# Retention in chunks of 64 tokens, with fp32 scores on eight tiles of the array

## The chip, the cores and the metric

The kernel runs on all 8 cores of one Trainium2 chip. Each core does two of the sixteen batch items on its own, and no core waits for another. The metric is the device time of the slowest core in microseconds (us). The kernel before takes 86.1 us (median of 3 runs, 86.08 to 87.23).

## The reference, cut to what matters

x is (16, 256, 128), D = 128. One block computes `x + retention(xn) + ffn(xn)` with xn the layer norm of x.

```
retention(xn):                       # 16 heads of 8, T = 256
    q, k, v = xn @ Wq.T, xn @ Wk.T, xn @ Wv.T
    attn[h,i,j] = (q_i . k_j) * gamma_h ** (i - j) / sqrt(8)   for i >= j, else 0
    y = attn @ v
    yn = (y - mean) / sqrt(var + eps)      # per item and head, over all tokens
    return (yn * gn_weight + gn_bias) @ Wo.T
ffn(z):                              # two rounds, 8 experts, F = 256
    zn = rmsnorm(z)
    combine = top 2 of 4 groups, best of 2 experts in each, as weights (token, expert)
    z = z + sum_e combine[:, e] * (silu(zn @ w1[e].T) @ w2[e].T)
```

## The kernel before

A core holds its 512 tokens as four tiles of 128. The feed-forward part is the skeleton: two rounds `r`, each a walk over 16 steps `s`, one per half expert. At a step the PE makes the hidden layer for all 512 tokens (`expert_up`, L434: three fp32r matmuls of 512 columns, high and low parts, into the banks `up`), ACT applies silu (`hidden`, L661), and at given steps the PE multiplies back (`expert_down`, L476: eight fp32 matmuls of 128 columns, each two records in the trace) and DVE adds the weighted result into `z` or `total` (`weigh`, L783). The first two steps are done in halves of the tokens (`half_up`), because between the rounds `z` is normalised, transposed (`norm_transpose`, L405) and split into `zhi` and `zlo` by ACT and DVE. A round ends with `ending` (L488), the last two experts tile by tile.

Everything else is fitted in by hand. Tables `PE_AT`, `ACT_AT`, `DVE_AT` and `POOL_AT` say at which (round, step) each piece of the router and the retention is issued on each engine, and `others` on each engine issues what is due. Every engine executes strictly in that order and waits on semaphores.

Retention goes as follows. `ret_proj` (L510) makes q and k, transposed, for all tokens. ACT and DVE split them into high and low fp32r parts (`ret_parts_high`, `ret_parts_low`); SyncE writes these to DRAM and reads them back in another layout (`store_queries`, `store_keys`, `load_queries_keys`, L354 to L378), into `kstack` (96 rows: four heads, eight places, three copies) and the block-diagonal `qblk`. One matmul of 96 rows and 512 columns then gives the scores of four heads of a tile of 128 keys against 128 queries (`ret_score`, L533); there are eight for an item, in the two banks `score`. DVE multiplies each by the decay mask, 128x512 (`ret_mask`, L913), into `A`. `ret_av` (L552) multiplies with the values, 16 matmuls on the four 32-column tiles of the array for a tile of tokens. The second tile of tokens also gets what the first one left as a state: `ret_kv` (L517) makes k and v by token, `ret_k0` and `ret_state` build the state, and `ret_earlier` (L548) adds it with one full-array matmul. Then come the group norm (`ret_stats` on DVE, small operations on POOL, `ret_head_mean`, `ret_norm`) and `ret_out` (L573). Item 0 is scored at the end of round 0, item 1 during round 1; the values of item 0 are multiplied between the rounds.

Of the kernel before, what the change touches and what calls it, by code (L numbers as in the profile page):

```python
# [32 lines left out]
GH = 4  # L33
G = H // GH
COPIES = 3
HROWS = COPIES * DH
ROWS = GH * HROWS
# [18 lines left out]
GN_OPS = 13  # L56
V_COPIES = 3

QUERY_PARTS = (1, 1, 0)
KEY_PARTS = (2, 3, 2)  # L60
# [8 lines left out]
    "down": ((0, 6), (0, 7), (0, 9), (0, 10), (0, 13), (0, 14),  # L69
             (1, 7), (1, 8), (1, 10), (1, 11), (1, 13), (1, 15)),  # L70
    "score": ((0, 12), (0, 12), (0, 13), (0, 13), (0, 14), (0, 14), (0, 15), (0, 15),
              (0, K + 1), (0, K + 1), (1, 4), (1, 4), (1, 7), (1, 7), (1, 8), (1, 8)),
    "values": ((0, K), (0, K), (1, 10), (1, 10)),
    "head_mean": ((1, 3), (1, 12)),
    "output": ((1, 8), (1, 15)),
# [4 lines left out]
    "parts": ((0, 2), (0, 3)),  # L80
    "values": ((0, 4), (0, 5)),
    "mean": ((1, 3), (1, 12)),
    "norm": ((1, 6), (1, 14)),
# [5 lines left out]
    "parts": ((0, 2), (0, 2)),  # L89
    "keys": ((0, 4), (0, 5)),  # L90
    "state": ((0, 6), (0, 7)),
    "moments": ((0, K + 1), (1, 10)),
    "attention": ((1, 8), (1, 15)),
}
POOL_AT = {
    "moments": ((0, K + 1), (1, 10)),
    "total": (1, 4),
    "affine": ((1, 3), (1, 12)),
# [10 lines left out]
for _table, _items in ((HEAD, (("ident", P), ("minus_half", TI), ("earlier", NG * NG), ("wins_needed", NG),  # L109
                               ("router", NR), ("norm_w", 1), ("gn_w", 1), ("gn_b", 1))),  # L110
                       (TAIL, (("kdecay_tok", P), ("qdecay", P), ("headmask", P), ("headmean", P)))):
# [5 lines left out]
NTAIL = TAIL["headmean"][1]  # L117


def query_rows():  # L120


    import numpy as np

    h, d, g = np.meshgrid(np.arange(GH), np.arange(DH), np.arange(G), indexing="ij")
    return (g * GH + h).reshape(-1), d.reshape(-1)

# [12 lines left out]
def tail_constants():  # L140


    import numpy as np

    gamma = 1.0 - 2.0 ** (-5.0 - np.arange(H))
    qhead, _ = query_rows()
    vhead = np.arange(P) // DH
    ahead = np.arange(P)[None, :] - np.arange(P)[:, None]
    decay = np.where(ahead[:, None, :] >= 0, gamma[None, :, None] ** np.maximum(ahead, 0)[:, None, :], 0.0)
    same = (vhead[:, None] == vhead[None, :]).astype(float)  # L150
    small = {
        "kdecay_tok": gamma[qhead][None, :] ** -np.arange(P)[:, None].astype(float),
        "qdecay": gamma[qhead][:, None] ** np.arange(P, T)[None, :] / np.sqrt(DH),
        "headmask": (qhead[:, None] == vhead[None, :]).astype(float),
        "headmean": same / DH,
    }
    return (np.concatenate([small[n] for n in TAIL], 1).astype(np.float32),
            (decay / np.sqrt(DH)).reshape(P, H * P).astype(np.float32))
# [31 lines left out]
def program(nc, x, head, w_proj, w1, w2, tail, decay, out):  # L190
    qk_dram = nc.dram_tensor("query_key_parts", (BC, 2, GH, DH, COPIES, G, T), F32, kind="Internal").ap()

    with ExitStack() as ctx:
# [20 lines left out]
        decay_sb = sb("decay_sb", [P, G, GH * P])  # L214
# [35 lines left out]
        parts = sb("parts", [P, 4, ITEM], F32R)  # L250
        kstack = sb("kstack", [ROWS, BC, G, T], F32R)
        qblk = sb("qblk", [ROWS, GH, BC, G, T], F32R)
        q1 = sb("q1", [P, BC, P])
        vpad = sb("vpad", [P, BC, TB, G, GH, GH, DH])
        v0 = sb("v0", [P, BC, P])
        k0 = sb("k0", [P, BC, P])
        state = sb("state", [P, BC, P])
        A = sb("A", [P, TB, G, GH, P])
        gst = sb("gst", [P, 6])
        gsq = sb("gsq", [P, 4])  # L260
        gmv = sb("gmv", [P, 2])
        ghm = sb("ghm", [P, 2])
        gv = sb("gv", [P, 7])
# [7 lines left out]
        kv_bank = (yy, mix)  # L271

# [46 lines left out]
        s_parts_hi = sem("s_parts_hi")  # L319
        s_parts_lo = sem("s_parts_lo")  # L320
        s_q1 = sem("s_q1")
        s_parts_stored = [sem(f"s_parts_stored_{b}") for b in range(BC)]
        s_stack = [sem(f"s_stack_{b}") for b in range(BC)]
# [4 lines left out]
        s_state_sb = sem("s_state_sb")  # L328
        s_score = sem("s_score")
# [9 lines left out]
        s_zero_q = sem("s_zero_q")  # L339
# [9 lines left out]
        def _(sp):  # L349
# [4 lines left out]
            def store_queries(b):  # L354
                sp.wait_ge(s_parts_hi, 1)
                sp.wait_ge(s_parts_lo, 1)
                for c, q in enumerate(QUERY_PARTS):
                    sp.dma_start(qk_dram[b, 0].rearrange("h d c g n -> (h d) c g n")[:, c],  # L358
                                 parts[:, q, b * T:(b + 1) * T].bitcast(F32)).then_inc(s_parts_stored[b], 16)

            def store_keys(b):
                sp.wait_ge(s_parts_hi, 2)
                sp.wait_ge(s_parts_lo, 2)
                for c, k in enumerate(KEY_PARTS):
                    sp.dma_start(qk_dram[b, 1].rearrange("h d c g n -> (h d) c g n")[:, c],  # L365
                                 parts[:, k, b * T:(b + 1) * T].bitcast(F32)).then_inc(s_parts_stored[b], 16)

            def load_queries_keys(b):
                sp.wait_ge(s_parts_stored[b], 2 * 16 * COPIES)
                if b == 0:  # L370
                    sp.wait_ge(s_zero_q, 3)
                for h in range(GH):
                    sp.dma_start(qblk[HROWS * h:HROWS * (h + 1), h, b].rearrange("p g n -> p (g n)").bitcast(F32),  # L373
                                 qk_dram[b, 0, h].rearrange("d c g n -> (d c) (g n)"))\
                        .then_inc(s_stack[b], 16)
                sp.dma_start(kstack[:, b].rearrange("p g n -> p (g n)").bitcast(F32),
                             qk_dram[b, 1].rearrange("h d c g n -> (h d c) (g n)"))\
                    .then_inc(s_stack[b], 16)  # L378

# [10 lines left out]
            sp.dma_start(decay_sb[:], decay.rearrange("p (g n) -> p g n", g=G)).then_inc(s_decay, 16)  # L390
            store_queries(0)
            store_keys(0)
            store_queries(1)
            load_queries_keys(0)
            store_keys(1)
            load_queries_keys(1)
# [7 lines left out]
        def _(pe):  # L404
            def norm_transpose(r, n):  # L405

                if r > 0 and n == 1:
                    pe.wait_ge(s_acc, acc_of(r - 1, LAST, 2))
# [79 lines left out]
            def ending(r, half):  # L488
# [6 lines left out]
                else:  # L495

                    pe.wait_ge(s_A, TB * G * (r + 1) - 1)
# [19 lines left out]
            def ret_kv(b):  # L517

                if b == 1:
                    pe.wait_ge(s_logit_sb, 1)  # L520
                o, first = kv_bank[b], b * T
                pe.matmul(o[:, 0:2 * P], xT[:, first:first + P], wproj[:, 1:3, :].rearrange("p a n -> p (a n)"),
                          start=True, stop=True, skip_group_check=True)
                pe.matmul(o[:, 2 * P:3 * P], xT[:, first + P:first + T], wproj[:, 2, :], start=True, stop=True,
                          skip_group_check=True).then_inc(s_kv, 1)

            def ret_state(b):
                pe.wait_ge(s_k0, b + 1)
                pe.wait_ge(s_v, V_COPIES * (b + 1))
                pe.matmul(kv_bank[b][:, 3 * P:4 * P], k0[:, b, :], v0[:, b, :], start=True, stop=True)\  # L530
                    .then_inc(s_state, 1)

            def ret_score(b, n):  # L533
                g, t = n // TB, n % TB
                toks = slice(t * P, (t + 1) * P)
                if n == 0:
                    pe.wait_ge(s_stack[b], 16 * (GH + 1))
                    if b == 0:
                        pe.wait_ge(s_parts_lo, 2)
                        pe.wait_ge(s_q1, BC)  # L540
                    else:

                        pe.wait_ge(s_acc, acc_of(0, LAST - 1, TI - 1))
                wait(pe, s_A, b * TB * G + n - 1)
                pe.matmul(score[n % 2][:, :], kstack[:, b, g, toks], qblk[:, :, b, g, toks], start=True, stop=True)\  # L545
                    .then_inc(s_score, 1)

            def ret_earlier(b):  # L548

                pe.matmul(yy[:, P:2 * P], state[:, b, :], q1[:, b, :], start=True, stop=False, skip_group_check=True)  # L550

            def ret_av(b, t):  # L552
                if t == 0:
                    pe.wait_ge(s_state_sb, BC)
                    wait(pe, s_yn, b)
                pe.wait_ge(s_A, b * TB * G + TB * (G - 1) + t + 1)
                for h in range(GH):
                    for g in range(G):
                        mm = pe.matmul(yy[32 * g:32 * g + 32, t * P:(t + 1) * P],  # L559
                                       vpad[:, b, t, g, h, :, :].rearrange("p a d -> p (a d)"),  # L560
# [550 lines left out]
```

## Time and profile before

| | |
|---|---|
| median of 3 runs | 86.1 us |
| the profiled execution | 86.33 us, span 84.7 us on its slowest core |
| spans of the 8 cores | 84.0 to 84.7 us, granted clock 0.998 to 1.0 |
| busy | PE 77.7, PEld 67.3, DVE 52.8, ACT 31.9, POOL 15.4 us |
| DMA | 7.55 MB, of it 3.0 MB for q and k to DRAM and back |

PE is the matmul side of TensorE and PEld its weight loads. A fp32 matmul stands as two records (passes), each with its own weight load. The recorded duration of a matmul is longer than the distance between the starts of two neighbours, because they are pipelined; what a matmul costs is read from that distance.

### The profile page before, as it was taken

The page shows a single profiled execution, that of the slowest core. Times are in us where ns is not written, and L with a number is a line of the kernel's source. Part 1 is how long each engine was busy: PE and PEld are TensorE (multiplying, and loading weights), DVE is VectorE, ACT ScalarE, POOL GpSimd, SP SyncE. Part 2 cuts the span into 40 slices and gives each one's busy share as a digit, 9 for nine tenths or more (in the row PEclk, how much of TensorE's full clock was granted, in tenths as well). Part 3 has the DMA queues.
Part 4 walks back from the last instruction along what each step waited for, and adds up shares of the span by engine and source line. Part 5 has one row for each costly group of instructions (what it writes and reads, how often), then busy time and mean ns, then how long its engine had stood idle before and what let it go on. Part 6 is the DMA issues. An engine that isn't in the chain of part 4 may idle for free.

```text
span 84.7 us, 2055 instructions; the slowest of 8 cores (84.0 to 84.7 us)
## 1 busy us (share of the span) xinstructions
PE 77.7 (92%) x602; PEld 67.3 (79%) x602; DVE 52.8 (62%) x184; ACT 31.9 (38%) x67; POOL 15.4 (18%) x38
## 2 busy tenths in 40 slices
PE   2999998999999979994999999999999999999970
PEld 2999875589989948892797859769899789989960
DVE  2998866988660456479887448775859521450890
ACT  3924379895223253022011225865205002525000
POOL 5988000000000000000014104265000013340000
PEclk9999999999999999999999999999999999999999
DMA  0978999632567881750000000000000000000011
GB/s 0 185 177 311 298 365 325 240 117 80 187 199 93 197 251 57 155 162 12 0 0 0 8 0 0 0 0 0 0 12 0 0 0 0 8 4 0 0 58 66
DMA packets 4538, 7.55 MB, mean 89 GB/s; under 512 B 560, under 2 KB 2736, under 8 KB 4400
## 3 DMA queue, kind: packets, MB, share of 16 engines
q1 hardware_dynamic: 4384, 7.34, 30.7%
q8 instruction: 5, 0.08, 0.5%
q10 hardware_dynamic: 144, 0.09, 0.4%
q14 instruction: 5, 0.04, 0.2%
HBM read 5.59 MB, written 1.84 MB: 88 GB/s over the span
## 4 chain that ended last, share of the span: by engine, by line
PE 66%; SPq 10%; DVE 7%; DMA 6%; issue 6%; ACT 1%; DVEq 0%; ACTq 0%
PE down L471 10%; PE down L473 10%; PE up L604 7%; DMA kstack<-query_key_parts 6%; PE up L443 5%; PE score L545 5%; PE yy L559 5%; PE up L444 4%; PE up L445 4%; SPq L358 4%; SPq L365 4%; DVE total L798 2%; SPq L373 2%; PE up L459 2%; PE up L465 2%
## 5 line engine op out<-in xcount | busy, mean ns | idle before, releaser
L666 ACT ACTIVATE hf<-up 128x512 f32<-128x512 f32 x32 | 19.0, 600 | 32.3 <-PE up L445 29.3
L471 PE MATMUL down<-w2nat,hf 128*128 128x128 f32 x112 | 21.7, 275 | 0.0
L473 PE MATMUL down<-w2nat,hf 128*128 128x128 f32 x112 | 21.7, 275 | 0.0
L471 PEld LDWEIGHTS down<-w2nat,hf 128*128 128x128 f32 x112 | 17.9, 191 | 1.2 <-issue 0.2
L473 PEld LDWEIGHTS down<-w2nat,hf 128*128 128x128 f32 x112 | 17.0, 192 | 0.0
L798 DVE SCALAR_TENSOR_TENSOR total<-down,combine_tok,total 128x128 f32<-128x128 f32 x28 | 8.1, 344 | 9.9 <-PE down L473 9.8
L443 PE MATMUL up<-zhi,w1hi 128*128 128x512 f32 x28 | 12.8, 457 | 0.3
L798 DVE SCALAR_TENSOR_TENSOR z_more<-down,combine_tok,z_more 128x128 f32<-128x128 f32 x28 | 8.1, 344 | 7.8 <-PE down L473 7.6
L920 DVE TENSOR_TENSOR A<-score,decay_sb 128x512 f32<-128x512 f32 x16 | 10.2, 681 | 1.5 <-PE score L545 1.4
L445 PE MATMUL up<-zlo,w1hi 128*128 128x512 f32 x28 | 11.0, 394 | 0.0
L444 PE MATMUL up<-zhi,w1lo 128*128 128x512 f32 x28 | 11.0, 394 | 0.0
L1000 POOL TENSOR_TENSOR rstd<-ms,hd 128x2 f32<-128x2 f32 x2 | 1.5, 750 | 37.0 <-DVE squares_dve L775 37.0
L545 PE MATMUL score<-qblk,kstack 96*128 96x512 f32 x16 | 5.8, 435 | 1.9 <-DVE A L920 1.2
L604 PE MATMUL up<-zeros 128*128 128x256 f32 x30 | 6.0, 387 | 1.6 <-DVE zeros L960 1.6
L443 PEld LDWEIGHTS up<-zhi,w1hi 128*128 128x128 f32 x28 | 5.3, 190 | 2.5 <-issue 1.9
L604 PEld LDWEIGHTS up<-zeros 128*128 128x128 f32 x30 | 5.9, 299 | 1.6 <-issue 1.6
L445 PEld LDWEIGHTS up<-zlo,w1hi 128*128 128x128 f32 x28 | 5.3, 188 | 1.2
L444 PEld LDWEIGHTS up<-zhi,w1lo 128*128 128x128 f32 x28 | 5.3, 190 | 0.7 <-issue 0.2
L545 PEld LDWEIGHTS score<-qblk,kstack 96*128 96x128 f32 x16 | 2.6, 189 | 3.3 <-issue 3.2
L559 PE MATMUL yy<-A,vpad 128*32 128x128 f32 x128 | 4.3, 276 | 0.0
L559 PEld LDWEIGHTS yy<-A,vpad 128*32 128x32 f32 x128 | 3.2, 109 | 0.5
L1049 POOL MEMSET qblk<- 96x4096 f32 x1 | 3.5, 3508 | 0.4 <-POOLq L1066 0.4
(141 smaller groups left out, 104.7 us busy)
## 6 DMA issues: line engine op xcount, KB each, us to landing
query_key_parts<-parts SPq DMA_DIRECT2D x12, 128.0 KB, 3.0
w1nat<-w SPq DMA_DIRECT2D x4, 256.0 KB, 6.4
w2nat<-w SPq DMA_DIRECT2D x4, 256.0 KB, 7.8
decay_sb<-decay SPq DMA_DIRECT2D x1, 1024.0 KB, 10.0
qblk<-query_key_parts SPq DMA_DIRECT2D x8, 96.0 KB
kstack<-query_key_parts SPq DMA_DIRECT2D x2, 384.0 KB
xin<-x SPq DMA_DIRECT2D x1, 256.0 KB, 2.9
wproj<-w_proj SPq DMA_DIRECT2D x1, 256.0 KB, 6.0
```

The source lines that it names most:

```text
L443: pe.matmul(o, w1hi[:, k, :], zhi[:], start=True, stop=False)
L444: pe.matmul(o, w1lo[:, k, :], zhi[:], start=False, stop=False)
L445: pe.matmul(o, w1hi[:, k, :], zlo[:], start=False, stop=True).then_inc(s_up, 1)
L471: pe.matmul(o[:, toks], hf[:, FC * e, toks], w2nat[:, FC * e, :], start=True, stop=False, skip_group_check=True)
L473: return pe.matmul(o[:, toks], hf[:, FC * e + 1, toks], w2nat[:, FC * e + 1, :], start=False, stop=True, skip_group_check=True)
L545: pe.matmul(score[n % 2][:, :], kstack[:, b, g, toks], qblk[:, :, b, g, toks], start=True, stop=True)\
L559: mm = pe.matmul(yy[32 * g:32 * g + 32, t * P:(t + 1) * P], vpad[:, b, t, g, h, :, :].rearrange("p a d -> p (a d)"), A[:, t, g, h, :], sta ...
L604: pe.matmul(up[0][:, 0:T], zeros[:, 0:P], zeros[:], start=True, stop=True)
L666: act.activation(hf[:, k, :], up[n % 2][:, :], ACT.Silu).then_inc(s_h, 1)
L798: dve.scalar_tensor_tensor(out=dst, in0=src, scalar=combine[:, e // PG, e % PG, t:t + 1], in1=dst, op0=ALU.mult, op1=ALU.add).then_inc(s_a ...
L920: dve.tensor_tensor(A[:, t, g].rearrange("p h q -> p (h q)"), score[n % 2][:, :], decay_sb[:, g, :], ALU.mult).then_inc(s_A, 1)
L1049: pool.memset(qblk[:, 0:2].rearrange("p h b g n -> p (h b g n)").bitcast(F32), 0.0)
```

## The change

The retention is cut into chunks of 64 tokens, four an item, both items treated together.

- q and k stay fp32 in SBUF (`qT`, `kT`); the parts, the DRAM tensor, `kstack`, `qblk` and their memsets are gone. DVE makes four masked copies of q, 128x512 each (`ret_masked`, step (0, 3)), ahead of `ret_k0`.
- A score matmul takes 32 rows, 64 keys and 128 moving columns (two heads times 64 queries) in fp32, on one of eight tiles of the array (4 row groups by 2 column groups). There are 32 in a burst and two bursts, at (0, 8) and (0, 12), into four full banks (`score` 0 and 1, `mix`, `yy`).
- The masks are eight multiplications of 128x512 rather than sixteen, all in round 0.
- `ret_kv` computes each chunk on two column tiles. There are three states an item: three state matmuls of 64 columns, and `ret_state` on DVE does a copy, two additions and three masked spreads an item. On the PE, states, keys and scores are now issued ahead of the expert's `down` of the same step.
- `ret_av` does 16 matmuls of 64 columns for each chunk on the four column tiles, and ahead of the chunks 1 to 3 of an item one full-array matmul of 64 columns. It all stands between the rounds: item 0 before `norm_transpose(1, 0)`, item 1 after it.
- Group norm and output are done for both items at once, at the places that item 0 had. `down` moves by a step here and there, and in round 0 `x_transpose` goes ahead of the logits.

```diff
-            def ret_score(b, n):
-                pe.matmul(score[n % 2][:, :], kstack[:, b, g, toks], qblk[:, :, b, g, toks], start=True, stop=True)\
+            def ret_score(n):
+                if n == 0:
+                    pe.wait_ge(s_keys, 1)
+                    pe.wait_ge(s_qmask, 2 * QP)
+                    pe.wait_ge(s_state_sb, STATES * BC)
+                wait(pe, s_A, QUARTERS * n)
+                for place in range(BURST):
+                    toks = slice((BURST * n + place) * Q, (BURST * n + place + 1) * Q)
+                    for side in range(2):
+                        for quarter in range(QUARTERS):
+                            rows = slice(QROWS * quarter, QROWS * (quarter + 1))
+                            o = score_bank[quarter][Q * side:Q * (side + 1), place * P:(place + 1) * P]
+                            mm = pe.matmul(o, kT[rows, toks], qmask[rows, side::2, toks], start=True, stop=True,
+                                           tile_position=(QROWS * quarter, Q * side), skip_group_check=True)
+            def ret_av(b):
...
+                for c in range(C):
+                    o = yy[:, b * T + c * Q:b * T + (c + 1) * Q]
+                    if c > 0:
+                        pe.matmul(o, state[:, b, c - 1, :], q1[:, b, (c - 1) * Q:c * Q], start=True, stop=False,
+                                  skip_group_check=True)
+                    for pair in range(QP):
+                        for quarter in range(QUARTERS):
+                            mm = pe.matmul(o[QROWS * quarter:QROWS * (quarter + 1)],
+                                           vpad[:, b, c, quarter, pair].rearrange("p t s d -> p (t s d)"),
+                                           A[:, b, c, quarter, pair * Q:(pair + 1) * Q], start=(c == 0 and pair == 0),
+                                           stop=(pair == QP - 1), tile_position=(0, QROWS * quarter),
+                                           skip_group_check=True)
+            def ret_masked():
+                dve.wait_ge(s_queries, 1)
+                dve.wait_ge(s_tail, 16)
+                for n in range(2 * QP):
+                    dve.tensor_scalar(qmask[:, n, :], qT[:], tail_of("own")[:, n:n + 1], None, ALU.mult)\
+                        .then_inc(s_qmask, 1)
+                for b in range(BC):
+                    dve.tensor_tensor(q1[:, b, :], qT[:, b * T + Q:(b + 1) * T], tail_of("qdecay"), ALU.mult)\
+                        .then_inc(s_q1, 1)
```

## Rows read from the trace of the kernel before

**Rows 1.** The page: busy time of each engine, share of the span, instructions.
```profile
PE 77.7 (92%) x602; PEld 67.3 (79%) x602; DVE 52.8 (62%) x184; ACT 31.9 (38%) x67; POOL 15.4 (18%) x38
```
**Rows 2.** The chain of waits, by engine, and one piece of it (start, us).
```profile
PE 66%; SPq 10%; DVE 7%; DMA 6%; issue 6%; ACT 1%; DVEq 0%; ACTq 0%
62.30 0.47 PE score L545 x2
```
**Rows 3.** Stages: length, busy PE, PEld, DVE, ACT, POOL, granted clock, DMA share, GB/s.
```profile
18.42:23.83 5.41, 5.41 (x46) 5.14 (x44) 3.55 (x13) 2.39 (x7) 0.00 (x0) 1.00 0.47 155
23.83:44.80 20.97, 19.07 (x131) 16.63 (x129) 12.95 (x38) 5.19 (x10) 0.53 (x1) 1.00 0.45 108
44.80:51.84 7.04, 6.87 (x94) 5.30 (x93) 4.31 (x14) 2.21 (x6) 0.97 (x2) 1.00 0.01 2
51.84:82.15 30.31, 30.12 (x256) 26.57 (x255) 17.43 (x66) 10.23 (x22) 6.88 (x27) 1.00 0.01 2
```
**Rows 4.** Groups of the page: count, busy us, mean ns, idle before them.
```profile
L471 PE MATMUL down<-w2nat,hf 128*128 128x128 f32 x112 | 21.7, 275 | 0.0
L920 DVE TENSOR_TENSOR A<-score,decay_sb 128x512 f32<-128x512 f32 x16 | 10.2, 681 | 1.5 <-PE score L545 1.4
```
**Rows 5.** PE in order of time: start, us, instruction, and what its idle time waited for.
```profile
31.75 0.70 PE L545 MATMUL score<-qblk,kstack 96*128 96x512 f32 x2 [0.62 <-DMA kstack<-query_key_parts]
40.22 1.06 PE L545 MATMUL score<-qblk,kstack 96*128 96x512 f32 x2 [1.16 <-DVE A L920]
```
**Rows 6.** PE in order of time, around the first keys, values and state.
```profile
16.50 0.59 PE L522 MATMUL yy<-wproj,xT 128*128 128x256 f32 x2
...
17.07 0.48 PE L443 MATMUL up<-zhi,w1hi 128*128 128x512 f32 x1
...
20.98 0.39 PE L530 MATMUL yy<-v,k 128*128 128x128 f32 x2
...
23.83 0.48 PE L443 MATMUL up<-zhi,w1hi 128*128 128x512 f32 x1
```
**Rows 7.** PE in order of time, logits: matmuls of few columns behind full weight loads.
```profile
51.62 0.26 PE L428 MATMUL mix<-router_w,zhi 128*128 128x24 f32 x1
51.73 0.25 PE L430 MATMUL mix<-router_w,zlo 128*128 128x12 f32 x1
```
**Rows 8.** Line 559 alone: window, its length, busy PE (matmuls begun), busy PEld (loads begun), clock.
```profile
44.85:44.95 0.10, 0.05 (x4) 0.05 (x8) 1.00 0.00 0
44.85:45.10 0.25, 0.20 (x8) 0.20 (x12) 1.00 0.00 0
44.85:45.20 0.35, 0.30 (x12) 0.30 (x16) 1.00 0.00 0
44.85:45.60 0.75, 0.70 (x28) 0.70 (x32) 1.00 0.00 0
```
**Rows 9.** PE in order of time, the values of item 1.
```profile
66.32 1.08 PE L559 MATMUL yy<-A,vpad 128*32 128x128 f32 x32
...
67.33 0.49 PE L550 MATMUL yy<-q,state 128*128 128x128 f32 x2
67.75 1.08 PE L559 MATMUL yy<-A,vpad 128*32 128x128 f32 x32
68.76 0.50 PE L443 MATMUL up<-zhi,w1hi 128*128 128x512 f32 x1
```
**Rows 10.** DVE in order of time.
```profile
16.11 1.28 DVE L896 TENSOR_TENSOR parts<-score,parts 128x512 fp32r<-128x512 f32 x2
...
17.71 0.15 DVE L876 SCALAR_TENSOR_TENSOR rt<-rt 128x4 f32<-128x4 f32 x1
...
19.27 0.69 DVE L762 TENSOR_TENSOR w1lo<-w1nat,w1hi 128x512 fp32r<-128x512 f32 x1
```
**Rows 11.** Groups by form: count, busy us, mean ns, idle before them.
```profile
L781 DVE TENSOR_SCALAR zn<-z_more,rstd 128x128 f32<-128x128 f32 x4 | 1.0, 282 | 0.7 <-POOL rstd L1000 0.7
L906 DVE TENSOR_TENSOR k<-yy,tl 128x128 f32<-128x128 f32 x1 | 0.3, 283 | 0.0
```
**Rows 12.** PE in order of time, between the rounds.
```profile
46.32 0.50 PE L411 MATMUL mix<-hd,zn 128*128 128x128 f32 x2
46.75 1.08 PE L559 MATMUL yy<-A,vpad 128*32 128x128 f32 x32
47.76 0.39 PE L459 MATMUL up<-zhi,w1hi 128*128 128x256 f32 x1
...
48.79 0.38 PE L411 MATMUL down<-hd,zn 128*128 128x128 f32 x2
49.12 0.71 PE L545 MATMUL score<-qblk,kstack 96*128 96x512 f32 x2
```

More of the change, by code:

```diff
@@ L32 @@
 DH = D // H
[L33 to L37, printed above, removed]
+C = T // 64
+Q = T // C
+PAIRS = H // 2
+QUARTERS = 4
+QP = PAIRS // QUARTERS
+QROWS = P // QUARTERS
+STATES = C - 1
+BURST = 4
 ROUNDS = 2
@@ L68 @@
     "state": ((0, 6), (0, 7)),
[L69 to L75, printed above, removed]
+    "down": ((0, 6), (0, 7), (0, 9), (0, 11), (0, 13), (0, 14),
+             (1, 6), (1, 7), (1, 9), (1, 11), (1, 13), (1, 14)),
+    "score": ((0, 8), (0, 12)),
+    "head_mean": (1, 3),
+    "output": (1, 8),
 }
@@ L79 @@
     "tanh": ((0, 2), (1, 2)),
-    "parts": ((0, 2), (0, 3)),
+    "queries": (0, 2),
+    "keys": (0, 3),
     "values": ((0, 4), (0, 5)),
-    "mean": ((1, 3), (1, 12)),
-    "norm": ((1, 6), (1, 14)),
+    "mean": (1, 3),
+    "norm": ((1, 6), (1, 7)),
 }
@@ L520, in ret_kv @@
                     pe.wait_ge(s_logit_sb, 1)
[L521 to L525, printed above, removed]
+                o = kv_bank[b][:, :].rearrange("p (a c n) -> p a c n", a=2, c=C)
@@ L548, in ret_earlier @@
[L548 to L560, printed above, removed]
-                                       A[:, t, g, h, :], start=(t == 0 and h == 0), stop=(h == GH - 1),
-                                       tile_position=(0, 32 * g), skip_group_check=True)
-                mm.then_inc(s_av, 1)
@@ new lines, in ret_head_mean, with ret_out @@
+            def ret_head_mean():
+                pe.wait_ge(s_logit_sb, 2)
+                pe.wait_ge(s_gn, 7)
+                pe.matmul(mix[:, T:T + 2 * BC], tail_of("headmean"), ghm[:].rearrange("p a b -> p (a b)"), start=True,
+                          stop=True).then_inc(s_gn_ps, 1)
+            def ret_out():
+                pe.wait_ge(s_yn, BC)
+                for t in range(TI):
+                    mm = pe.matmul(mix[:, t * P:(t + 1) * P], ynT[:, t // TB, t % TB, :], wproj[:, 3, :], start=True,
+                                   stop=True, skip_group_check=True)
@@ L792, in weigh @@
                     dve.wait_ge(s_acc, acc_of(r, e - 1, t))
-                if r > 0 and t == 0:
-                    wait(dve, s_attn, sum(last_before(at) < e for at in DVE_AT["attention"]))
+                if r > 0 and t == 0 and last_before(DVE_AT["attention"]) < e:
+                    dve.wait_ge(s_attn, 1)
                 bank_of = {LAST: ending_bank.get((e, t)), LAST - 1: ending_bank.get((e, t // TB))}
@@ L942, in others @@
                     weights_low(g)
+                for b in due(DVE_AT["state"], (r, s)):
+                    ret_state(b)
+                for b in due(DVE_AT["keys"], (r, s)):
+                    ret_k0(b)
+                for n in due(PE_AT["score"], (r, s)):
+                    ret_mask(n)
                 for n in due(PE_AT["down"], (r, s)):
```

398 lines of the change are left out of this document (183 added, 215 removed).

## The prediction, made before the changed kernel ran

> **What bounds the kernel now.** I read the busy shares first: PE works 92% of the span, the next engine 62% [rows 1]. The chain of waits is PE for 66%, and its SPq and DMA shares are the round trip of q and k through DRAM [rows 2]; so I looked at whether PE really waits for that. By stages, PE is idle for 1.9 us of the 21 between its step 8 and the end of round 0 and for almost nothing elsewhere, at a granted clock of 1.00 throughout [rows 3]. Two waits make that up: 0.6 us for the reloaded keys and 1.2 us for the masks at the end of the round [rows 5]. Everything else that the change saves on DVE or DMA lies beside a busy PE. So I count PE's issue distances, stage by stage, and look for new waits.
>
> **Unit costs.** A full-array fp32 pass of 128 columns costs 0.11 us: 16 passes of `down` a call, each group 21.7 us for 112 with the other line's passes between [rows 4]. A pass of 12 or 24 columns costs 0.11 too, so the load of 128 weight columns is a floor of 0.11 a pass [rows 7]. An old score matmul costs 0.235 [rows 2]. On the four column tiles passes go in waves of four: 4, 8, 12 and 28 begun at 44.95, 45.10, 45.20 and 45.60, so a wave every 0.109 us, which is one pass of 128 columns; inside a wave the four begin within 0.05 us, and eight loads begin beside them [rows 8]. So all four tiles stream at once and the loads overlap. Switching has a price: eight waves from 66.32 end at 67.22, the next load begins at 67.33, its two passes end by 67.66, and the tiled load begins at 67.75 [rows 9]. That is 0.10 of emptying the array either way, 0.11 for an exposed full load, 0.03 for a tiled one.
>
> **Keys, values, states (step 4 to 8).** `ret_kv` costs 0.57 now (16.50 to 17.07) [rows 6]. After: four chunks on two tiles, 7 half-array units of 0.107 = 0.75, plus 0.24 of switching, 0.99: +0.42 a call, twice. That moves the end of `up(6)` from 19.1 to 20.0. There PE meets `ret_state(0)`, now ahead of `down(0)`, which waits for `k0` and so for DVE. On DVE the parts (16.11) go, so the rest of the router, 17.71 to 19.27 now, ends at about 17.7 and the weights' low part at 18.3 [rows 10]. Then come the four masked copies, ahead of `k0`. No row shows a one-source DVE operation on 512 columns in SBUF. Nearest: at 128 columns one with a per-partition scalar takes 282 ns, as long as a two-source one (283) [rows 11], and a two-source one on 512 takes 0.69, with 0.60 between starts [rows 10]. I take 0.60 each: 2.4. Bounds: 0.28 (nothing for the extra columns) to 0.69. Two `q1` and two `k0` operations of 192 columns are at 0.27 between starts, the last one ends 0.35 after it began: +0.5, +0.6. `k0(0)` is ready at 21.9, the state matmuls start at 22.0, and PE has stood for 2.0 us. A `ret_state` is now six passes at the 0.11 floor, 0.67 for 0.22. From there to step 8: 2 x 0.67, two `down`, an `up`, that is 5.41 less an `up` (0.71) less two states (0.44) [rows 3] = 4.26. Step 8 begins at 22.0 + 1.34 + 4.26 = 27.6 rather than 23.83: **+3.8**. Behind the waiting state matmuls stands `down(0)` and with it all of the round; nothing covers them.
>
> The Trainium skill (VectorE: DVE Perf Modes, section "The perf-mode tier table") says that fp32 `tensor_scalar` within SBUF runs at twice the rate, 1227 ns for 2048 columns; by it a copy would cost about 0.34 between starts (an estimate from that page), and the sum would be 1.0 lower.
>
> **Steps 8 to the end of round 0.** Out go eight scores at 0.235 (1.9) and the waits: 1.9 of idle PE [rows 3], and the pair of scores at 40.22 that takes 1.06 for 0.47, as its second one waits for a mask too [rows 5]: 2.5. In come two bursts: 64 passes of 128 columns on eight tiles, 8 waves of 0.109 = 0.87, plus 0.15 into the mode and 0.21 out: 1.23 each, 2.5. The bounds are four passes in a wave (2.1 a burst) and no switching (0.9). DVE's four masks of a burst are 2.4 at 0.60; `down` reads other banks, the burst at step 12 needs masks of four steps earlier, and between it and the ending PE has three `up` and two `down` (5.7), twice what the masks take. **-1.9**.
>
> **Between the rounds.** Now 2.96 from 44.80 to the first `half_up` (47.76) [rows 3, 12]. After, for an item: 0.13 into the mode; 256 / 2 = 128 passes of 64 columns, 32 waves of 0.056 (half of 0.109) = 1.79; three full-array matmuls of 64 columns, each 0.10 + two loads of 0.11 + 0.05 + 0.13 = 0.50: 3.42. Then the transposes and switching, 0.47, item 1 at 3.3, and 0.10: 7.3, so +4.35. The bounds for a wave: 0.056 (the array) and 0.109 (as shown today, if loads or dispatch set it). From the first `half_up` on nothing moves: second transpose at +1.03, ACT's and DVE's split behind it; the two scores that fill there [rows 12] go, and PE waits instead. **+4.35**; the cover for it would have been PE idle time, and there is none.
>
> **Round 1.** Out go six scores (1.4), the values of item 1 (66.32 to 68.76 and 0.10 ahead: 2.5 [rows 9]) and one head mean of two passes (0.2). Group norm for both items is one more small POOL operation and stands where item 0's stood. **-4.15**, all PE time. DVE's masks leave this round, which is worth nothing: PE is busy for 30.1 of 30.3 us [rows 3].
>
> **Start and the rest.** The memsets and POOL's share of them lie beside the first loads: taken at 0, at best -0.2. `x_transpose` ahead of the logits moves DVE's router by 0.4, within its wait for ACT. DMA traffic falls by 3 MB beside PE.
>
> Sum: 3.8 - 1.9 + 4.35 - 4.15 = +2.1, of which 0.1 I give back for the start: 86.33 + 2.0 = 88.3. The profiled execution stands 0.23 above the median, so the forecast is **88.1 us**, +2.3%. About 2% (1.7 us) is what a measurement can tell from no change.
>
> **Rivals.**
> (A) *The copies are fast.* If a masked copy costs 0.34, PE stands 1.0 us rather than 2.0: 87.1, not slower than can be told. For it: no row has 512 columns. Against it: the 282 and 283 ns of [rows 11]. It turns the verdict from 0.5 us a copy down. If DVE were not late at all, 86.1.
> (B) *Short passes don't come faster than today.* The longest tiled run of today is 32 passes at 27 ns each; the change wants 128 in a row at 14 ns. If a wave stays at 0.109, item 0 and 1 cost 64 x 0.053 = 3.4 more: 91.5. Against it: four begin within 0.05 us [rows 8]. The Trainium skill (TensorE: Matmul & The Clock Gate, section "Wait — 56ns, not 53.3ns?") has it that starts never come closer than about 25 ns; by that the 384 passes of values and scores would take 9.6 us for 5.3, and 92.4 would be the time (an estimate from that page). The row's four starts within 0.05 us speak against it in a burst, not in a long run.
> (C) *Eight tiles run as four.* Two bursts at 2.1: +1.7, 89.8. For it: every wave of today has four passes. Against it: there are only four tiles today, and none of them waits for another [rows 8].
> (D) *The array is not emptied around a full matmul of 64 columns, and DVE is not late.* Six such matmuls between the values at 0.22 rather than 0.50 save 1.7, no wait at the states saves 2.0: 84.4, faster. For it: loads do begin ahead of their matmuls [rows 8]. Against it: [rows 9] twice shows 0.20 of empty PE.
>
> **Chances.** Forecast 0.42, of which 0.28 lies above 87.8; A 0.25 (0.07 of it near 86); B 0.13; C 0.07; D 0.13. Slower by over 2%: 0.28 + 0.13 + 0.07 = 0.48; faster by over 2%: 0.12; within: 0.40. The range leaves out the half of D that is below 85.5 and most of B's upper half: 85.5 to 91.5.
>
> **What would show it.** In the new trace: PE idle by about 2 us ahead of the first state matmul, released by DVE's `k0`; masked copies 0.60 apart; a burst of 64 passes in 1.2 us; 128 passes with three full-array matmuls in 3.4 us; round 1 of 26 us from the logits to PE's end. I am wrong if the copies are 0.35 apart, if waves of the values stay at 0.11, or if a wait appears for the group norm in round 1.

## The result and the profile after

The changed kernel takes 87.73 us (median of 20 executions), the kernel before 87.12 beside it (median of 20; the 86.1 of the three runs shown ahead was its lower end). The ratio is 1.013, with a 95% interval of 1.009 to 1.016: slower by about 1%, which is within 2%. A second comparison of the two gave 1.012 (1.008 to 1.016). One thing has to be known to read it: the comparison leaves out executions in which a core was disturbed, and that takes out more of the kernel before; over all executions the medians are 0.7% apart. The forecast was 88.1 us and +2.3%; the time lies in its range, but the step from "slower by over 2%" to "within 2%" was missed. That 87.73 lies so near to 88.1 is in part the base: the forecast counted from 86.1, and 1.3% on 86.1 would be 87.2.

The profiled execution took 87.43 us. From its page (the busy times, the granted clock in 40 slices, the DMA traffic):

```profile
span 85.9 us, 2262 instructions; the slowest of 8 cores (84.7 to 85.9 us)
PE 79.0 (92%) x752; PEld 68.3 (80%) x752; DVE 51.6 (60%) x189; ACT 31.0 (36%) x65; POOL 8.4 (10%) x24
PEclk9999999999999999999999999965999999999999
DMA packets 2298, 3.69 MB, mean 43 GB/s; under 512 B 240, under 2 KB 880, under 8 KB 2288
```

and from the list of its cores (span, mean granted clock):

```profile
core 5: 85.9 us, clock 0.980
```

The PE is the bound as before [rows 1], busy 1.3 us longer; the traffic has halved and gives nothing back. New against [rows 1, 3] is a hole in the granted clock on the slowest core. So the stages are read on the cores that have none. Each line of this table is the median over those cores (8 of before, 7 of after), from the starts of the instructions named:

| stretch | before | after | measured | forecast |
|---|---|---|---|---|
| start to the first `half_up` | 8.61 | 9.06 | +0.45 | -0.1 |
| to step 4 | 7.13 | 7.50 | +0.4 | 0 |
| step 4 to 6 | 2.68 | 3.66 | +0.98 | +0.84 |
| step 6 to 8 | 5.41 | 7.74 | +2.33 | +2.96 |
| step 8 to the end of round 0 | 20.46 | 19.22 | -1.24 | -1.9 |
| to the first `half_up` of round 1 | 2.96 | 5.55 | +2.59 | +4.35, with the next |
| to step 2 of round 1 | 4.08 | 3.85 | -0.23 | |
| to the PE's last matmul | 30.08 | 25.95 | -4.13 | -4.15 |
| tail | 2.90 | 2.78 | -0.12 | 0 |
| span | 84.3 | 85.3 | +1.0 | +2.0 |

The same stretches on core 5, which answer to [rows 3] (length, then busy time and number of instructions of each engine, the clock, DMA share and GB/s):

```profile
19.52:27.26 7.74, 6.56 (x55) 5.99 (x51) 6.84 (x25) 2.59 (x7) 0.00 (x0) 1.00 0.00 1
27.26:46.50 19.24, 19.24 (x251) 17.13 (x249) 12.86 (x37) 5.18 (x10) 0.54 (x1) 1.00 0.01 2
46.50:52.04 5.54, 5.54 (x145) 4.14 (x143) 2.33 (x10) 0.88 (x3) 0.96 (x2) 1.00 0.01 3
52.04:55.91 3.87, 3.03 (x28) 2.66 (x23) 1.15 (x3) 1.32 (x3) 0.68 (x5) 1.00 0.00 0
55.91:83.20 27.29, 27.29 (x182) 24.55 (x181) 13.41 (x57) 10.46 (x21) 3.59 (x11) 0.94 0.02 4
```

From step 8 on, PE has no idle time in round 0; that half of the change works as meant. It is idle for 1.2 us ahead of that (the first line), and for 0.8 around the start of round 1 (the fourth). The last line has no idle time either, but to the last matmul it takes 27.2 us where the other cores take 25.95, for its clock is 0.94.

From the timeline of DVE (start, duration, what, how often), and then from that of the PE (with the idle time before and its releaser):

```profile
18.55 1.67 DVE L889 TENSOR_SCALAR qmask<-qT,tl 128x512 f32<-128x512 f32 x4
20.67 0.74 DVE L901 TENSOR_TENSOR k<-yy,tl 64x192 f32<-64x192 f32 x2
```

```profile
21.66 0.85 PE L520 MATMUL yy<-v,k 128*128 128x64 f32 x6 [1.18 <-DVE k L901]
...
28.13 0.33 PE L537 MATMUL score<-qmask,kT 32*64 32x128 f32 x2
28.29 0.27 PE L537 MATMUL score<-qmask,kT 32*64 32x128 f32 x2
28.40 0.27 PE L537 MATMUL score<-qmask,kT 32*64 32x128 f32 x2
28.51 0.27 PE L537 MATMUL score<-qmask,kT 32*64 32x128 f32 x2
...
46.59 0.43 PE L553 MATMUL yy<-A,vpad 128*32 128x64 f32 x16
46.95 0.43 PE L549 MATMUL yy<-q,state 128*128 128x64 f32 x2
47.32 0.43 PE L553 MATMUL yy<-A,vpad 128*32 128x64 f32 x16
...
53.96 0.36 PE L439 MATMUL up<-zhi,w1hi 128*128 128x256 f32 x1 [0.72 <-ACT zhi L631]
```

Four things are to be seen. The four masked copies take 1.58 us from the first's start to the next operation's at 20.13 (0.40 each), `k0` is there at 21.4, and the PE has stood 1.18 us. The scores go in waves of eight, 0.11 us apart (28.29, 28.40, 28.51; the other six passes of a wave start between these lines, 28.31 to 28.34): eight tiles stream at once. A chunk's values are **16** passes, and a chunk with its full-array matmul comes every 0.73 us (46.59 to 47.32). And there is a new wait of 0.72 us at 53.96, where the two scores of [rows 12] had stood.

### The profile page after: what moved, and what is told of

Its sections match the earlier page's. It is cut to its first block, busy times and chain, and to the rows that moved or that the text cites. A ratio compares the mean times of both kernels' runs of the same rounds, so it can differ in the third digit from the quotient of the medians.

```text
span 85.9 us, 2262 instructions; the slowest of 8 cores (84.7 to 85.9 us)
## 1 busy us (share of the span) xinstructions
PE 79.0 (92%) x752; PEld 68.3 (80%) x752; DVE 51.6 (60%) x189; ACT 31.0 (36%) x65; POOL 8.4 (10%) x24
## 4 chain that ended last, share of the span: by engine, by line
PE 82%; DVE 9%; issue 4%; ACT 1%; DVEq 0%; ACTq 0%
PE down L451 14%; PE down L453 14%; PE up L423 8%; PE up L425 7%; PE up L424 7%; PE up L593 6%; PE yy L553 3%; PE yy L549 3%; PE up L439 2%; PE score L537 2%; PE up L445 2%; DVE qmask L889 2%; PE up L451 1%; DVE total L789 1%; PE mix L408 1%
## 5 line engine op out<-in xcount | busy, mean ns | idle before, releaser
L451 PE MATMUL down<-w2nat,hf 128*128 128x128 f32 x112 | 21.7, 275 | 0.0
L453 PE MATMUL down<-w2nat,hf 128*128 128x128 f32 x112 | 21.7, 275 | 0.0
L423 PE MATMUL up<-zhi,w1hi 128*128 128x512 f32 x28 | 14.1, 503 | 0.6 <-DVE w1lo L753 0.6
L425 PE MATMUL up<-zlo,w1hi 128*128 128x512 f32 x28 | 11.6, 413 | 0.0
L424 PE MATMUL up<-zhi,w1lo 128*128 128x512 f32 x28 | 11.5, 410 | 0.0
L593 PEld LDWEIGHTS up<-zeros 128*128 128x128 f32 x30 | 5.3, 274 | 1.6 <-issue 1.6
L553 PE MATMUL yy<-A,vpad 128*32 128x64 f32 x128 | 3.4, 225 | 0.0
L933 DVE TENSOR_TENSOR A<-score,decay_sb 128x512 f32<-128x512 f32 x4 | 2.6, 686 | 1.2 <-PE yy L537 1.2
L758 DVE SCALAR_TENSOR_TENSOR zlo<-down,hd,zhi 128x256 fp32r<-128x256 f32 x2 | 1.0, 484 | 3.7 <-ACT zhi L631 3.7
L439 PE MATMUL up<-zhi,w1hi 128*128 128x256 f32 x8 | 2.5, 313 | 0.7 <-ACT zhi L631 0.7
L1063 POOL TENSOR_TENSOR scales<-ab,hd 128x2 f32<-128x2 f32 (+1 forms) x3 | 2.4, 823 | 5.1 <-DVE ab L739 4.8
L753 DVE TENSOR_TENSOR w1lo<-w1nat,w1hi 128x512 fp32r<-128x512 f32 (+1 forms) x5 | 2.9, 583 | 0.0
## 6 DMA issues: line engine op xcount, KB each, us to landing
hd<-head ACTq DMA_DIRECT2D x1, 83.5 KB, 2.7
```

What stands on the lines that cost most here:

```text
L423: pe.matmul(o, w1hi[:, k, :], zhi[:], start=True, stop=False)
L424: pe.matmul(o, w1lo[:, k, :], zhi[:], start=False, stop=False)
L425: pe.matmul(o, w1hi[:, k, :], zlo[:], start=False, stop=True).then_inc(s_up, 1)
L439: pe.matmul(o, w1hi[:, k, :], zhi[:, cols], start=True, stop=False, skip_group_check=True)
L451: pe.matmul(o[:, toks], hf[:, FC * e, toks], w2nat[:, FC * e, :], start=True, stop=False, skip_group_check=True)
L453: return pe.matmul(o[:, toks], hf[:, FC * e + 1, toks], w2nat[:, FC * e + 1, :], start=False, stop=True, skip_group_check=True)
```

## The experiments

Two theories stood after the result. Of the time: it is the sum of separate stretches of PE, each of which can be taken back alone. Of the clock: the granted clock falls to 1.2 GHz (0.50 in the rows) for some 3 us where the PE had stood idle shortly before. "An ordinary core" below is one whose mean clock is at least 0.99.

### The masked copies, put off

```diff
-    "masked": (0, 3),
+    "masked": (0, 5),
...
```

(`ret_k0` also takes over the wait for its table that the copies had.)

> Edit to the changed kernel: DVE makes the masked copies of q and q1 at step 5, behind both k0, not at step 3 ahead of them. Theory (the masked copies, 0.40 us each between starts, make DVE late with k0, and PE stands for it): the idle 1.1 to 1.2 us of PE before the first state matmul goes, the first up of step 8 begins 1.2 us earlier (26.8 rather than 28.0 on an ordinary core), nothing gives it back, and the ratio to the kernel before falls from 1.013 to 0.999. Rival (the wait only moves): DVE is then late with the spread states, the first burst of scores waits for them at step 8, and the ratio stays above 1.008.

Measured: ratio 1.013 (1.004 to 1.023). Step 6 to 8 fell from 7.74 to 6.37, and step 8 to the end of the round rose from 19.22 to 20.35. The PE's waits, of an ordinary core (us in total, times, longest):

```profile
PE score L537 <- DVE state L910: 1.0, 1, 1.0
```

The rival holds in the main: the wait for `k0` is gone and one of 1.0 us stands ahead of the first burst, whose states DVE now makes last; 0.2 us is gained in all. The copies cost DVE the same time wherever they stand ahead of the burst. The first stretch fell by 1.37 us, more than the 1.2 of idle time that the trace shows.

### The expert's down ahead of the states

```diff
+                for n in due(PE_AT["down"], (r, s)):
+                    expert_down(*divmod(n, WHOLE))
                 for b in due(PE_AT["state"], (r, s)):
                     ret_state(b)
...
-                for n in due(PE_AT["down"], (r, s)):
-                    expert_down(*divmod(n, WHOLE))
```

> Edit to the changed kernel: at steps 6 and 7 PE does the whole down of the expert ahead of the state matmuls, as in the kernel before; all else as in the changed kernel. Theory (the 1.2 us stop is there because nothing that is ready stands ahead of the state matmuls): down(0), 0.9 us, fills the stop, 0.3 us of it stays, and step 8 begins 0.9 us earlier after step 6 (6.8 us rather than 7.7). Rival (as with the copies put off to step 5, where the stop only moved to the first burst of scores): DVE now gets the states 0.6 to 0.9 us later, its six operations an item are not done at step 8, and PE waits there for what it had saved; step 6 to the end of round 0 stays at 27.0 us.

Measured: ratio 0.997 (0.984 to 1.009), too wide to tell anything, so the stretches decide. Step 6 to 8 takes 6.32, better than the theory's 6.8: all of the stop is covered, not 0.9 of it. Step 8 to the end of the round takes 20.07, with this wait in it:

```profile
PE score L537 <- DVE state L909: 0.8, 1, 0.8
```

Both were half right: 0.6 of the 1.2 us is gained (26.4 for 27.0), the rest moved on.

### Copies put off and bursts two steps later

```diff
-    "score": ((0, 8), (0, 12)),
+    "score": ((0, 10), (0, 13)),
```

on top of the first experiment's edit.

> Edit to the changed kernel: the masked copies at step 5 behind both k0, and the two bursts of scores at steps 10 and 13 rather than 8 and 12. With the copies alone put off, PE lost its 1.1 us wait for k0 and got one of 1.1 us for the states at the first burst. Theory (DVE has the work done in time if PE asks for it two steps later): neither wait is left, step 6 to the end of round 0 falls from 27.0 to 25.8 us, and spans of cores whose clock is not lowered from 85.0 to 83.8 us. Rival (DVE is full in this stretch, so the wait moves on to the masks of the second burst, in front of the values or of the ending): it stays above 26.6.

Measured: step 6 to the end of round 0 takes 25.6 us; the median ordinary core ends at 83.6 (83.5 in the profile) rather than 85.1; the ratio of 0.998 (0.988 to 1.008) is too wide to tell the gain by itself. All waits that are left on the PE of core 4 (the first is the start's):

```profile
PE up L593 <- DVE zeros L972: 1.6, 1, 1.6
PE up L439 <- ACT zhi L631: 0.7, 1, 0.7
PE up L423 <- DVE w1lo L753: 0.6, 1, 0.6
```

So neither the price of the copies nor DVE's load is the limit in this order, only the step at which the PE asks for them: 1.4 us are a matter of order.

### The logits first again

```diff
-                if r == 0:
-                    x_transpose()
                 others(r, 0)
+                if r == 0:
+                    x_transpose()
```

> Edit to the changed kernel: PE does the first round's logits ahead of the transposes of z, as in the kernel before. Theory (the transposes ahead make DVE's router and, behind it, the low part of the second weight group late by 0.6 us, and PE stands 0.6 us for it at step 4): that wait falls to 0.0 to 0.2 us, a wait for xT of 0.3 us comes back at the first projection, step 4 begins 0.3 to 0.5 us earlier after the first half_up (7.1 us after it, as in the kernel before, rather than 7.5); ratio 1.013 less 0.005 = 1.008. DVE's k0 is then early by as much, so the stall at the states gives nothing back. Rival (order costs nothing, since x lands late anyway and DVE's chain is as long): 7.5 us stay, ratio 1.013.

Measured: ratio 1.004 (0.998 to 1.009), which doesn't exclude the theory's 1.008; from the first `half_up` to step 4 7.1 us, as in the kernel before. The 0.6 us for w1lo, which still stands in the fence above, is not among the waits of this kernel:

```profile
PE yy L520 <- DVE k L901: 1.2, 1, 1.2
PE up L439 <- ACT zhi L631: 0.7, 1, 0.7
PE score L495 <- ACT xT L658: 0.3, 1, 0.3
```

The theory holds. The prediction had let the router go later by 0.4 "within its wait for ACT"; but behind the router on DVE stands the low part of the second weight group, which the PE needs at step 4.

### An item's state matmuls together

```diff
                 for c in range(C):
                     o = yy[:, b * T + c * Q:b * T + (c + 1) * Q]
-                    if c > 0:
-                        pe.matmul(o, state[:, b, c - 1, :], q1[:, b, (c - 1) * Q:c * Q], start=True, ...)
+                    if c == 1:
+                        for j in range(1, C):
+                            pe.matmul(yy[:, b * T + j * Q:...], state[:, b, j - 1, :], q1[:, b, ...], start=False, ...)
```

> Edit to the changed kernel: in an item's values the three full-array state matmuls follow each other behind the first chunk, so the array changes between column tiles and whole twice an item, not six times. Theory (a change of tiling costs about 0.1 us of an empty array each way beside the exposed load, 0.5 us for a full matmul of 64 columns): four fewer pairs, each worth 0.28 us, so the time between the last down of round 0 and the first half_up of round 1 falls from 5.55 to 4.4 us, ratio 1.000. Rival (the 0.5 us is the full matmul's own: its two passes with weights behind each other, whatever stands beside it): it falls by 0.2 at most, ratio 1.010.

Measured: 4.42 us where there were 5.55, ratio 0.992 (0.984 to 1.001), below the 1.000 of the theory; its ordinary cores take 83.8 us. Its PE, core 2:

```profile
46.62 0.43 PE L553 MATMUL yy<-A,vpad 128*32 128x64 f32 x16
46.98 0.88 PE L549 MATMUL yy<-q,state 128*128 128x64 f32 x6
47.79 0.88 PE L553 MATMUL yy<-A,vpad 128*32 128x64 f32 x48
48.60 0.44 PE L391 MATMUL mix<-hd,zn 128*128 128x128 f32 x2
```

An item takes 1.98 us for 2.54 (46.59 to 49.13), and the work is the same: four changes of tiling fewer are 0.56 us, 0.14 each. The theory holds to 0.02 us.

### The clock: filling the wait of round 1

```diff
                     norm_transpose(r, 1)
+                    for _ in range(4):
+                        pe.matmul(score[1][:, 0:T], zeros[:, 0:P], zeros[:], start=True, stop=True)
                 half_up(r, 0, 1)
```

> Edit to the changed kernel: four matmuls of zeros (128x256, into a bank that nobody reads then) stand in PE's wait of 0.7 us ahead of the second half of round 1's first ups. Theory (on one to three cores the granted clock falls to 1.2 GHz for some 3 us at 57 to 60 us, because PE had been idle 0.7 us after the sparse passes of the values; that makes the slowest core 0.8 us later): the filling keeps the clock at 1.00 on all cores, up to step 2 of round 1 the marks stay as they are within 0.1 us, the slowest core falls to 85.3 us of span, ratio 1.013 less 0.010 = 1.003. Rival (the values on tiles themselves, 46.5 to 52.0, bring the dip, the short wait does not): mean clocks of 0.98 stay on one to three cores, ratio 1.013.

Here is the hole itself, core 5 of the changed kernel, by microseconds (columns as above; the clock is the third from the end):

```profile
56.00:57.00 1.00, 1.00 (x5) 0.86 (x5) 0.74 (x7) 0.15 (x2) 0.47 (x3) 0.83 0.00 0
57.00:58.00 1.00, 1.00 (x4) 0.71 (x4) 0.71 (x4) 0.91 (x4) 0.00 (x0) 0.50 0.08 16
58.00:59.00 1.00, 1.00 (x5) 0.90 (x4) 0.86 (x6) 0.76 (x3) 0.00 (x0) 0.50 0.00 0
59.00:60.00 1.00, 1.00 (x4) 0.81 (x3) 0.74 (x7) 0.02 (x1) 0.63 (x4) 0.50 0.00 0
60.00:61.00 1.00, 1.00 (x4) 0.50 (x4) 0.69 (x4) 0.75 (x2) 0.86 (x2) 0.96 0.00 0
```

0.50 is 1.2 GHz; a PE that is never idle does half its work there. The same hole, within a microsecond, stands on all nine cores with a mean of 0.98 in the profiles of the changed kernel and of those variants that keep the 0.7 us wait. The timed executions give only the mean clock of each core. Counted over them, on dies with at most two lowered cores and none below 0.97, 48 of 236 cores of the changed kernel (20%) have a lowered mean. With the filling it is 0 of 96; in the same comparison the two kernels with the copies put off and with the logits first have it on 28 of 140. The median is 87.06 us, the ratio 1.006 (1.000 to 1.012), and the stretches are as they were, to 0.02 us. The theory holds for the clock. The gain in time, 0.7% rather than 1.0, is not clear of the two intervals; the slowest core's span falls from 86.1 to 85.5 us (medians), and what then sets it is the start (below).

The wait isn't the whole story: the kernel with the state matmuls together keeps the wait, unfilled, and has a lowered mean on only 7 of 92 cores (8%). No run tells whether the shorter values ahead of the wait do that, or chance.

### The clock without the tiled values

> Leaves out the values' 64 tiled matmuls an item, and does in their place, for each chunk, four full-array matmuls of zeros (128x256, 0.107 us each, so about the time of the eight tiled passes and their switching); the state matmuls and the wait of 0.7 us ahead of the second half of round 1's ups stay. It tells what lowers the clock at 56 us. Theory (the wait ahead of the second half is what matters, since filling it left no core with a lowered clock in 12 runs): some of the cores still show a mean clock of 0.98, as often as 19% of them. Rival (it takes both, the passes of 32 columns of the array before it and the wait): no core, or under 5%, shows 0.98.

Measured: 2 of the 16 cores so counted have a mean of 0.98. In the profile three of the eight cores (0, 2 and 5) have the hole, from about 56.5 to 60 us. That is too few for a rate, but it shows that the values' passes on tiles aren't needed for it. The median is 88.64 us on a chip where the kernel before took 87.48; its ordinary cores take 85.0, as those of the changed kernel.

### The clock in the kernel before

> Edit to the kernel before: two matmuls of zeros (128x256, 0.107 us each) stand between its two scores and the second half of round 1's first ups, where its PE is idle by 0.06 and 0.11 us. Among the runs of the kernel before in the three comparisons so far, 34 of 260 cores (13%) show a mean clock of 0.98, so the lowered clock is no property of the changed kernel alone. Theory (in both kernels it comes from the thin stretch between the rounds): with the filling no core or under 3% shows 0.98, and the time is 0.5 to 1% below the kernel before, as the 0.1 us that the filling costs is less than what the slowest core gains. Rival (the kernel before has its lowered clocks elsewhere): 13% stay and the ratio is 1.001.

> Edit to the kernel before: the two scores between the rounds are put at step 2 of round 1, so that PE waits 0.6 us ahead of the second half of round 1's first ups, as in the changed kernel, whose values on tiles and switching it lacks. Theory (an idle PE in that place is what lowers the clock): 20% or more of the cores show 0.98 for 13%; the time of the others stays within 0.2 us, as the two scores' 0.47 us only move from a wait to round 1, +0.4. Rival (the frequency does not depend on that wait): 13% as before.

Over three comparisons, 52 of 436 cores of the kernel before (12%) had a lowered clock too. Filling before its round 1 left 8 of 104 (8%, beside 18 of 176 or 10% of the kernel before in the same comparison), so the theory of the place fell; the profile of that run shows where the hole is, here on core 3, and this stretch is the kernel before unaltered:

```profile
38.00:39.00 1.00, 0.14 (x1) 0.00 (x0) 1.00 (x4) 0.60 (x1) 0.00 (x0) 1.00 0.02 8
39.00:40.00 1.00, 0.58 (x2) 0.33 (x2) 0.88 (x3) 0.00 (x0) 0.00 (x0) 1.00 0.00 0
40.00:41.00 1.00, 1.00 (x5) 0.84 (x6) 1.00 (x2) 0.00 (x0) 0.00 (x0) 0.72 0.00 0
41.00:42.00 1.00, 1.00 (x7) 1.00 (x6) 0.16 (x1) 0.00 (x0) 0.00 (x0) 0.50 0.00 0
```

It follows the wait for the masks of [rows 5] (1.15 us on this core, ended at 39.29), which the change removes, and costs this core 1.6 us (21.7 from step 8 to the end of the round for 20.1 on its neighbour). Its ratio of 0.994 (0.989 to 0.999) isn't explained by this; that stays open.

Moving the two scores into round 1 did more than open a gap: their masks then stood late on DVE, and the PE waited 3.4 us for them beside the 0.7. Its waits and, by two microseconds, its clock on core 5:

```profile
PE score L545 <- DVE A L920: 3.4, 2, 2.3
PE up L459 <- ACT zhi L644: 0.7, 1, 0.7
```

```profile
54.00:56.00 2.00, 1.65 (x9) 1.04 (x7) 1.55 (x10) 1.60 (x7) 0.37 (x2) 1.00 0.00 0
56.00:58.00 2.00, 0.07 (x1) 0.10 (x1) 1.76 (x8) 0.34 (x1) 1.28 (x6) 0.91 0.00 0
58.00:60.00 2.00, 2.00 (x5) 1.40 (x6) 1.79 (x6) 0.00 (x0) 0.87 (x2) 0.50 0.00 0
60.00:62.00 2.00, 2.00 (x6) 1.54 (x5) 0.26 (x1) 0.64 (x2) 0.39 (x1) 0.50 0.00 0
```

The ratio is 1.068 (1.060 to 1.075), and 7 of the 8 cores of its profile have a lowered clock (35 of 40 over its five executions), where 8 to 20% had it behind waits of 0.7 to 1.1 us. On core 5 it lasts from 57.6 to 64.4 us, twice as long as elsewhere; cores 4 and 5 also have the hole at 40.6 us, as the kernel before. More idle PE goes with more and longer holes. It doesn't answer what it was made for, the 0.7 us wait alone in the kernel before.

### The changed kernel again, and the four edits together

> The changed kernel once more, unaltered, for the comparison on the same chip. Theory: ratio to the kernel before 1.013 as first measured, within 1.009 to 1.017, 20% of the cores with a mean clock of 0.98, the others at 85.0 us of span. Rival (the 1.3% depends on the chip): a ratio below 1.005.

> Changed kernel with four edits together: logits ahead of the transposes of z, masked copies at step 5 with the bursts at steps 10 and 13, the three state matmuls of an item together, and four matmuls of zeros in the wait of round 1. Theory (the terms are separate stretches of PE and add): 0.4 + 1.2 + 1.1 us off every core (span of an ordinary core 82.3 for 85.0 us), no lowered clock, ratio to the kernel before 1.013 less 0.008 for the clock less 0.031 = 0.97, with 0.96 as the best end. Rival (DVE becomes the bound: with PE's start earlier, the waits for w1lo, k0 or the states come back): only the 1.1 us between the rounds and the clock stay, ratio 0.985 to 0.99.

> The kernel with the four edits together once more, unaltered, as its interval was wide (0.954 to 0.986). Theory: the four terms are worth 2.8 us on every core (82.2 for 85.0 us) and the filling takes the lowered clock away, ratio 0.967 to 0.973. Rival (its lead came partly from disturbed runs of the kernel before on that chip): 0.977 to 0.985, which is what 82.2 for 84.2 us of span alone would give, that is 0.977.

Measured: the changed kernel 1.012 (1.008 to 1.016). All four edits: 84.83 us and 0.970 (0.954 to 0.986), the second time 84.10 us beside 87.09 and **0.969 (0.965 to 0.973)**, 3% faster than the kernel before. An ordinary core takes 82.2 us for 84.9 (medians over the executions of the second comparison), and none of 48 cores had a lowered clock there. In the first comparison 22 of 48 had one, all on one die; in its profile that is a stretch at 0.81 from about 65 to 72 us, and no core has the hole of 56 to 60 us. What is left of its waits (core 4, first comparison):

```profile
PE up L593 <- DVE zeros L974: 1.6, 1, 1.6
PE score L495 <- ACT xT L660: 0.3, 1, 0.3
PE up L439 <- ACT zhi L633: 0.2, 1, 0.2
```

The terms add, as the theory had it: the three stretches fall by 0.4 + 1.4 + 1.1 = 2.9 us, and the ordinary cores' spans by 2.7 to 2.8.

## Why the prediction was right or wrong, step by step

The forecast's time came out near; its largest new term did not, and the two were brought together by luck, as the last paragraph of this section adds up.

**Between the rounds: the failed step.** "256 / 2 = 128 passes of 64 columns, 32 waves" an item is wrong by a factor of two, as is the list of the change ahead of it, which gives `ret_av` 16 matmuls a chunk. It is 8 matmuls, 16 passes (46.59, x16), so 64 passes in 16 waves and 0.90 us an item rather than 1.79. The prediction's own prices were right: with 16 waves its sum is 5.5 us, and 5.55 were measured. The half-width wave (0.056), the 0.50 for a full matmul between tiled ones (0.73 a chunk less 0.22) and the sameness of the half ups stand; the latter is even 0.2 shorter, as the two scores that stood there took longer than the wait that replaces them. The whole term is +2.4, not +4.35.

**Step 4 to 8: right in mechanism and place, too large by 0.5.** `ret_kv` costs 0.49 more a call (0.42 forecast), the states 0.61 to 0.69 (0.67). The PE stands for `k0`, but 1.2 us rather than 2.0. The mis-sized price is the masked copy: 0.40 us rather than 0.60, nearer to rival A's 0.34; and the PE comes 0.5 later itself, through the kv matmuls and step 4's wait. The Trainium skill (VectorE: DVE Perf Modes, section "The perf-mode tier table") gives this kind of operation the double rate. The trace agrees in direction, with 0.40 between starts where two-source ones of the same size have 0.60 [rows 10]; that is less than double, and above the 0.34 estimated from the page.

**Step 8 to the end of round 0: right, read on the wrong core.** A burst takes 1.3 us (the `up` ahead of it starts at 27.26, the one behind at 29.27, less 0.71 for an `up`; 1.23 forecast). The 1.9 us of idle PE was that of core 5, where the reloaded keys had been 0.6 us late; the median core had 0.5 less to gain: -1.24, and -1.73 on core 5 itself.

**Round 1: -4.15 forecast, -4.13 measured.**

**Start: taken at nothing, +0.85 in the profile.** Two causes. The transposes ahead of the logits cost 0.4, as the experiment showed. The other 0.45 stands ahead of the first `half_up`. There the PE does thirty matmuls of zeros and then transposes `zn`. Core 2, whose first `half_up` at 9.06 is the median, before and after:

```profile
7.37 0.38 PE L411 MATMUL mix<-hd,zn 128*128 128x128 f32 x2
```

```profile
1.64 6.49 PE L593 MATMUL up<-zeros 128*128 128x256 f32 x30 [1.64 <-DVE zeros L971]
7.96 0.38 PE L391 MATMUL mix<-hd,zn 128*128 128x128 f32 x2
```

On DVE of this core, and then on the PE of core 5 in the same execution:

```profile
6.86 0.60 DVE L747 TENSOR_SCALAR zn<-xin,mv,scales 128x128 f32<-128x128 f32 x2
```

```profile
1.64 5.53 PE L593 MATMUL up<-zeros 128*128 128x256 f32 x30 [1.64 <-DVE zeros L971]
7.00 0.38 PE L391 MATMUL mix<-hd,zn 128*128 128x128 f32 x2
```

Core 2 has its `zn` at 7.46 and transposes only at 7.96, behind the zeros; cores 0, 1 and 3 do likewise. The load of x is not what they wait for: DVE waits for it on cores 2 and 7 alone (0.40 and 0.82 us), and only on core 7 does that reach the first `half_up`. The same thirty matmuls take 5.53 us on core 5 and 6.49 on core 2. What sets their pace isn't shown. It differs from execution to execution in both kernels: the first transpose starts between 7.1 and 7.8 us in the profile of the kernel before and between 6.8 and 8.0 in that of the changed one, and the median core's first `half_up` at 8.9 in the profile of the kernel before with fillings, at 8.5 in the second one of the changed kernel. So much of the 0.45 is chance. Not all, it seems: the other lines of the table add up to +0.55, and over all executions ordinary cores stand at 84.2 and 85.0 to 85.1, +0.8 to +0.9. The 0.25 to 0.35 between them stay open.

**The clock: not foreseen.** The prediction read 1.00 in every stretch of one core of one execution [rows 3] and took the clock for settled. Both kernels lose it on some cores, behind the place where the PE last stood; the change closes the one place (waits of [rows 5]) and opens another, where two scores had filled [rows 12]. As both have it, it adds little to the ratio: the ordinary cores' +0.8 to +0.9 us are 1.0% already. But a core that has it ends 1.1 us later (86.1 for 85.0), and at 20% of the cores most executions have one among the eight.

**The rivals.** A (fast copies, 87.1) is nearer to what happened than the forecast in this step: 0.40 a copy and a stop of 1.2 us, for its 0.34 and 1.0. B is refuted: 16 passes of 64 columns and the way to the next matmul take 0.36 us, where four waves of 0.109 alone would be 0.44; with the passes counted right its price would have been half, too. The rule of the Trainium skill (TensorE: Matmul & The Clock Gate, section "Wait — 56ns, not 53.3ns?") that starts are never closer than some 25 ns doesn't hold on tiles: of the scores eight started every 0.11 us here. C is refuted by the same rows of the scores. D's empty array is real (0.14 a change), its gain was had only by the edit. The errors partly cancelled: with the passes counted right, the same sum gives 2.0 - 1.8 = +0.2 us, where +1.0 was measured. The forecast came near the time by luck: an error of +1.8 stood over other terms that it had missed by 0.8 the other way.

## What to carry to other kernels

Count matmuls in the loop nest, not in the tensors: one factor of two was larger than all the price errors together. On an in-order engine a wait that is taken away at one consumer stands at the next one of the same producer; move the consumers too, then measure. Changes of tiling are paid per change (0.14 us here), so group the full-array matmuls. And fill an idle PE with zeros where the wait can't be avoided: here it cost nothing, and the lowered clock, on 20% of the cores, was on none of 96.

## What the runs showed of the hardware that was not expected

A wait of the PE of only 0.7 us, ended at 53.96, is followed on 20% of the cores by a stretch at 1.2 GHz (on core 5 from 56.7 to 60.1 us); in the kernel before 12% have one, and where it was seen it followed the 1.1 us wait for masks; with waits of 4.1 us in sum 7 of 8 cores had it. Which of the cores it hits differs from execution to execution. fp32 score passes of 32 rows start eight within 0.11 us, one every 14 ns, on the eight tiles of the array. A change between column tiles and the whole array cost 0.14 us. Thirty equal matmuls of zeros at the start took 5.5 us on one core and 6.5 on another of the same execution.
